# New orders of TensorE, ScalarE, VectorE and GpSimd work, and a new PSUM bank plan, in a four-stage audio network

**Profile.** One profiled execution on the slowest core, in us unless ns is written; L12 is line 12 of the kernel. 1 busy time (PEld: TensorE's weight loads), 2 busy tenths in 40 slices (PEclk: granted clock), 3 DMA queues, 4 the chain that ended last, 5 costly groups with the idle time before them and its releaser, 6 DMA issues.

```text
span 136.2 us, 3833 instructions
## 1 busy us (share of the span) xinstructions
PE 131.4 (96%) x1514; PEld 80.8 (59%) x1514; DVE 91.1 (67%) x237; ACT 84.8 (62%) x174; POOL 29.8 (22%) x45
## 2 busy tenths in 40 slices
PE   6999999999999999999999999999999999999991
PEld 6644666898555875554665533657654676446550
DVE  0105777999449985545685526899993999857662
ACT  3048886546579534528999058999997788136010
POOL 5000066999915202260000002200000400000000
PEclk9999999999999999999999999999999999999999
DMA  4999000000000000000000000000000000000113
GB/s 124 316 427 442 34 0 5 0 5 5 2 2 0 5 0 5 0 0 0 0 5 0 5 0 7 0 5 0 5 2 5 0 0 5 0 0 2 54 54 108
DMA packets 1601, 5.55 MB, mean 41 GB/s; under 512 B 176, under 2 KB 816, under 8 KB 1456
## 3 DMA queue, kind: packets, MB, share of 16 engines
q1 hardware_dynamic: 1584, 5.31, 10.5%
HBM read 4.57 MB, written 0.74 MB: 39 GB/s over the span
## 4 chain that ended last, share of the span: by engine, by line
PE 88%; DMA 4%; ACT 3%; DVE 1%; SPq 1%; issue 1%
PE psum L515 8%; PE psum L368 8%; PE psum L661 8%; PE psum L647 5%; PE psum L495 5%; PE psum L687 4%; DMA X<-xblk 4%; PE psum L527 3%; PE psum L327 3%; PE psum L402 3%; PE psum L505 3%; PE psum L669 2%; PE psum L680 2%; PE psum L454 2%; PE psum L345 2%; PE psum L624 2%
## 5 line engine op out<-in xcount | busy, mean ns | idle before, releaser
L1068 ACT ACTIVATE e<-psum,W 128x360 f32<-128x360 f32 x16 | 8.5, 558 | 9.1 <-PE psum L661 9.1
L661 PE MATMUL psum<-hid,W 128*64 128x360 f32 x64 | 13.6, 477 | 0.0
L1294 POOL TENSOR_TENSOR xl<-x,xh 128x360 fp32r<-128x360 f32 x4 | 3.5, 886 | 45.4 <-DVE xh L1492 45.1
L368 PE MATMUL psum<-sq,W 128*128 128x360 f32 x32 | 12.7, 487 | 0.2 <-ACT sq L937 0.2
L1515 DVE TENSOR_SCALAR hid<-psum 128x360 f32<-128x360 f32 x17 | 8.6, 528 | 5.9 <-PE psum L505 5.9
L515 PE MATMUL psum<-hid,W 128*64 128x360 f32 x64 | 12.3, 485 | 0.0
L943 ACT ACTIVATE rstd<-psum,eps 128x360 f32<-128x360 f32 x20 | 11.2, 558 | 1.8 <-PE psum L368 1.3
L937 ACT ACTIVATE sq<-psum 128x360 f32<-128x360 f32 x16 | 7.5, 467 | 7.1 <-PE psum L345 4.9
L1705 DVE TENSOR_TENSOR ge<-psum,e 128x360 f32<-128x360 f32 x16 | 7.8, 527 | 6.0 <-PE psum L669 3.6
L1697 DVE TENSOR_SCALAR hid<-psum,W 128x360 f32<-128x360 f32 x21 | 11.6, 583 | 0.4 <-PE psum L650 0.4
L1385 DVE TENSOR_TENSOR x<-psum,rstd 128x360 f32<-128x360 f32 x16 | 8.4, 530 | 4.1 <-ACT rstd L947 3.9
(11 more groups left out here) (212 smaller groups left out, 304.1 us busy)
## 6 DMA issues: line engine op xcount, KB each, us to landing
W<-wpack SPq DMA_DIRECT2D x1, 2410.0 KB, 11.8
X<-xblk SPq DMA_DIRECT2D x4, 368.0 KB, 5.3
out<-X SPq DMA_DIRECT2D x4, 180.0 KB, 1.9
W<-wpack SPq DMA_DIRECT2D x1, 387.0 KB, 6.5
W<-wpack SPq DMA_DIRECT2D x1, 193.5 KB, 2.4
```

The source lines that it names most:

```text
L368: mm(ps(t), w("mean"), sq[:, c, :], start=True, stop=True).then_inc(full(t), 1)
L661: last = mm(ps(t, half[j]), w("eW2", x * D, D), hid[:, c % 2, h * EX + x, :], start=True, stop=True)
L1068: f(e2[:, c % 2, i, :], ps(t), ACT.Relu, bias=w("eb2", i % 2, 1)).then_inc(free(t), 1)
```

**Old kernel.**

| what | before |
|---|---|
| time, median of 3 runs | 138.04 us (137.99 to 139.95) |
| the profiled execution's own time | 137.98 us |
| its span in the trace | 136.2 us |
| TensorE (PE) busy | 131.4 us, 96% |
| VectorE (DVE) busy | 91.1 us, 67% |
| ScalarE (ACT) busy | 84.8 us, 62% |
| GpSimd (POOL) busy | 29.8 us, 22% |
| PE's share of the chain that ended last | 88% |
| granted TensorE clock | 1.00 in every stretch |

**Computes.**

```python
h = tok(x)                                    # patches @ W + b, then a layer norm
h = h + attn(layernorm(h))                    # softmax attention, batch norm, relu, + x
h = h + ffn(layernorm(h))                     # argmax router, 32 small experts of width 16
h = h + phase_attn(layernorm(h))              # tanh/cos/sin phases, causal linear attention
h = h + gated_mlp(layernorm(h))               # shared MLP + 4 experts, top-2 softmax gates

# ffn:       idx = argmax(x @ router_w.T + router_b); relu(relu(x @ W1[idx] + b1[idx]) @ W2[idx] + b2[idx])
# gated_mlp: shared(x) + sum over the two best experts of weight * expert(x)
```

**Patch.** The instructions that compute are the same, but for four products on still data (`keep_busy`) that are dropped between the attention and the batch norm. The order of calls changes on TensorE, ScalarE, VectorE and GpSimd, and the list of tiles of each PSUM bank with them. TensorE's whole order:

```diff
@@ -713,8 +713,8 @@
             variance(0, 2)
             centre(1, h0, 0)
             variance(0, 3)
+            fold_values()
             centre(1, h0, 1)
-            fold_values()
             variance(1, 0)
             centre(1, h0, 2)
             variance(1, 1)
@@ -742,70 +742,69 @@
             weigh(1)
             weigh(2)
             weigh(3)
-            keep_busy(("cen2", 1), 4)
+            router_bias(1)
+            router_bias(0)
+            centre_early(0)
             bn_average()
-            centre_early(0)
             centre_early(1)
             centre_early(2)
             centre_early(3)
             centre_late(0)
-            router_bias(0)
             centre_late(1)
             variance(2, 0)
+            variance(2, 1)
             centre_late(2)
-            variance(2, 1)
             centre_late(3)
             router_logits(0)
             variance(2, 2)
             variance(2, 3)
             hidden_tokens(0, 0)
+            router_logits(1)
+            router_bias(2)
             router_bias(3)
-            router_bias(1)
-            router_bias(2)
-            router_logits(1)
             one_hot_rows(0)
             router_logits(2)
+            router_logits(3)
+            hidden_route(0, 0)
             hidden_tokens(0, 1)
-            hidden_route(0, 0)
             hidden_tokens(0, 2)
             hidden_route(0, 1)
-            router_logits(3)
-            routed_out(0, 0)
-            one_hot_rows(1)
+            hidden_tokens(0, 3)
             hidden_route(0, 2)
             hidden_tokens(1, 0)
+            hidden_route(0, 3)
+            one_hot_rows(1)
+            routed_out(0, 0)
+            hidden_route(1, 0)
             hidden_tokens(1, 1)
-            hidden_route(1, 0)
             hidden_tokens(1, 2)
+            hidden_tokens(1, 3)
             hidden_route(1, 1)
+            hidden_route(1, 2)
+            hidden_route(1, 3)
             routed_out(0, 1)
             routed_out(1, 0)
-            hidden_tokens(0, 3)
-            hidden_tokens(1, 3)
-            hidden_route(0, 3)
-            hidden_route(1, 2)
-            hidden_route(1, 3)
+            routed_out(0, 2)
             routed_out(1, 1)
-            routed_out(0, 2)
+            routed_out(0, 3)
             routed_out(1, 2)
-            routed_out(0, 3)
             one_hot_rows(2)
             routed_out(1, 3)
-            one_hot_rows(3)
             centre(3, h2, 0)
             hidden_tokens(2, 0)
-            hidden_tokens(3, 0)
+            variance_and_centre(3, 0, h2, 1)
             hidden_route(2, 0)
-            variance_and_centre(3, 0, h2, 1)
-            hidden_route(3, 0)
             hidden_tokens(2, 1)
+            one_hot_rows(3)
             variance(3, 1)
-            routed_out(2, 0)
             hidden_route(2, 1)
             hidden_tokens(2, 2)
+            hidden_tokens(3, 0)
             hidden_tokens(3, 1)
+            hidden_route(3, 0)
             hidden_route(2, 2)
             hidden_route(3, 1)
+            routed_out(2, 0)
             encode_first(0)
             encode_first(1)
             values_pair(0)
@@ -813,18 +812,18 @@
             encode_second(1)
             hidden_tokens(2, 3)
             hidden_tokens(3, 2)
+            hidden_tokens(3, 3)
             hidden_route(2, 3)
-            hidden_tokens(3, 3)
             hidden_route(3, 2)
-            routed_out(2, 1)
+            hidden_route(3, 3)
             routed_out(3, 0)
             scores_pair(0)
+            routed_out(3, 1)
+            routed_out(2, 1)
+            retrieve_pair(0)
             routed_out(2, 2)
-            routed_out(3, 1)
-            retrieve_pair(0)
+            centre(4, h3, 0)
             routed_out(2, 3)
-            centre(4, h3, 0)
-            hidden_route(3, 3)
             routed_out(3, 2)
             variance_and_centre(4, 0, h3, 1)
             centre(3, h2, 2)
@@ -834,94 +833,94 @@
             gate_logits(0)
             variance(3, 3)
             gate_logits(1)
-            shared_first(0)
             expert_first(0, 0)
             expert_first(0, 1)
-            expert_first(0, 2)
             encode_first(2)
             values_pair(1)
             encode_first(3)
+            shared_first(0)
             encode_second(2)
-            shared_second(0)
             encode_second(3)
             expert_first(1, 0)
             expert_first(1, 1)
-            expert_first(0, 3)
+            shared_second(0)
             expert_first(1, 2)
             expert_second(0, 0)
+            expert_second(0, 2)
             expert_second(1, 0)
-            expert_second(0, 2)
+            expert_second(1, 2)
             scores_pair(1)
-            expert_first(1, 3)
+            expert_first(0, 2)
             shared_second(1)
             retrieve_pair(1)
-            expert_second(1, 2)
+            expert_first(0, 3)
+            expert_first(1, 3)
+            centre(4, h3, 2)
             expert_second(0, 1)
-            centre(4, h3, 2)
+            variance_and_centre(4, 2, h3, 3)
             gate_rows(0)
             gate_rows(1)
-            variance_and_centre(4, 2, h3, 3)
-            expert_second(1, 1)
+            variance(4, 3)
             gate_spread(0, 0)
-            variance(4, 3)
+            gate_spread(0, 2)
+            gate_spread(0, 1)
             gate_spread(1, 0)
             gate_spread(1, 2)
-            gate_spread(0, 2)
-            gate_spread(0, 1)
-            expert_second(1, 3)
+            shared_third(0)
+            expert_second(0, 3)
             gate_logits(2)
-            expert_second(0, 3)
+            expert_second(1, 1)
             gate_logits(3)
-            shared_first(1)
+            expert_third(0, 0)
             expert_first(2, 0)
             expert_first(2, 1)
+            expert_first(2, 2)
+            gate_spread(1, 1)
+            gate_spread(1, 3)
+            gate_spread(0, 3)
+            expert_third(0, 2)
+            shared_third(1)
+            expert_second(1, 3)
+            expert_second(2, 0)
+            expert_second(2, 2)
+            expert_third(1, 0)
+            expert_third(1, 2)
+            expert_third(0, 1)
+            expert_third(1, 1)
+            expert_third(0, 3)
+            expert_third(1, 3)
+            shared_first(1)
             expert_first(3, 0)
+            expert_first(3, 1)
             shared_second(2)
-            expert_first(2, 2)
+            expert_first(2, 3)
             shared_second(3)
-            expert_first(3, 1)
             expert_first(3, 2)
             expert_first(3, 3)
-            expert_first(2, 3)
-            expert_second(2, 0)
-            shared_third(0)
-            shared_third(1)
+            gate_rows(2)
+            gate_rows(3)
             expert_second(3, 0)
-            expert_third(0, 0)
-            expert_third(0, 2)
-            expert_third(1, 0)
-            expert_second(2, 2)
-            expert_second(3, 2)
-            expert_third(0, 1)
-            expert_third(1, 2)
             expert_second(2, 1)
-            gate_spread(1, 1)
-            gate_spread(1, 3)
-            gate_rows(2)
-            gate_spread(0, 3)
-            gate_rows(3)
-            expert_second(3, 1)
-            expert_third(1, 1)
-            expert_third(0, 3)
             expert_second(2, 3)
+            gate_spread(3, 0)
+            gate_spread(3, 2)
             gate_spread(2, 0)
-            gate_spread(3, 0)
+            gate_spread(3, 1)
+            gate_spread(3, 3)
             gate_spread(2, 2)
             gate_spread(2, 1)
-            gate_spread(3, 2)
-            gate_spread(3, 1)
-            gate_spread(3, 3)
             gate_spread(2, 3)
-            expert_third(1, 3)
+            expert_second(3, 2)
             shared_third(2)
+            expert_second(3, 1)
             shared_third(3)
             expert_third(2, 0)
             expert_second(3, 3)
-            expert_third(3, 0)
             expert_third(2, 2)
             expert_third(2, 1)
+            expert_third(3, 0)
+            expert_third(2, 3)
             expert_third(3, 2)
-            expert_third(2, 3)
             expert_third(3, 1)
             expert_third(3, 3)
 
```

The lists of the PSUM banks, the ScalarE order, the GpSimd order and the VectorE order change likewise; of VectorE's, the part of the second group's gates:

```diff
-            gate_bias(1)
             gate_max(1)
-            gate_shift(1)
-            gated(0, 1)
             expert_space(2)
             expert_out(2, 0, 0)
-            expert_out(2, 0, 1)
-            expert_space(3)
-            expert_out(3, 0, 1)
+            gate_shift(1)
             gate_sum(1)
-            expert_out(2, 1, 1)
-            expert_out(2, 2, 1)
-            expert_out(3, 0, 0)
-            expert_out(3, 1, 1)
             gate_inverse(1)
+            split4_hi(3)
+            gated(0, 3)
             gate_share(1)
+            expert_out(2, 1, 0)
             top_share(1)
             top_marks(1)
             top_ranks(1)
-            expert_out(2, 3, 1)
-            expert_out(3, 3, 0)
             top_rank(1)
+            gated(1, 1)
```

(338 more changed lines are left out.)

**Effect.** Change in run time: -0.7%.

The kernel went from 138.35 us to 137.10 us (medians of 14 runs each). The ratio of the two is 0.993, with a 95% interval of 0.991 to 0.9951; by the ratio the gain is 0.97 us, between 0.68 and 1.25 us. It is small, but clear of the noise.

A forecast was written before the change was run, and what follows sets the result against it. The prediction took TensorE to bound the kernel, busy 131.4 of 136.2 us. Savings of 1.7 and 0.4 us made 2.1 us at best; a third lost to new waits left 1.3 us, so 136.7 us, range 135.5 to 138.1 us.

The forecast's parts named there:

- Ten fewer changes of shape at 0.16 to 0.20 us: From batch norm to last product, changes of shape fall from about 75 to about 65, at 0.17 us each: 1.7 us.
- All of it on the path while TensorE has no gaps: Behind the batch norm, the whole 1.7 us from fewer changes of shape shortens the kernel, as TensorE has no gaps.
- New waits of 0.8 us, a third of the 2.1 us: New waits take a third of the 2.1 us, as VectorE is busy 12.15 of 15 us where gates are made.
- The router biases in the batch norm's wait, 0.4 us: Two router biases, about 0.2 us each, move into TensorE's wait for the deviation until 37.12 us, saving 0.4 us.
- dropping the idle products itself gives nothing: Around the batch norm, removing TensorE's 1.09 us of idle products was claimed to save no time by itself.
- The way to the other side: TensorE waits 3 us as VectorE makes second-group gates before chunk 3's expert evacuations: about 139.7 us; over 2% slower: chance 0.04.

**Why the prediction came out right, and which of its steps were wrong.**

The forecast was 136.7 us, in a range of 135.5 to 138.1, from three terms: fewer changes of shape (-1.7 us), the router biases moved into the batch norm's wait (-0.4 us), new waits (+0.8 us). The kernel took 137.10 us, by the ratio 0.97 us less than before. The direction and the range held. A change of shape is a product that has another shape on the array (whole, column half, row half or quarter) than the one ahead of it.

**The main cause is the regrouping of TensorE's products behind the batch norm: fewer changes of shape, less the waits that the new order brought.** With the batch norm's stretch put back as it was and all else of the change kept, the kernel still took 0.9947 of the time before (0.9928 to 0.9966), 0.73 us of the 0.97 us gained. That this part comes from the changes of shape is read from the traces, as no run took back the regrouping alone: the work is the same, 9 changes fewer at 0.17 us are 1.5 us, and the trace kept 0.68 - 0.05 = 0.63 us behind the first router logits, so that waits and the like took 0.9 us. Shorter waits can't have paid for it: TensorE's idle time from there to the last VectorE instruction grew from 0.42 to 0.74 us. Between the first router logits and the second gate logits, with the batch norm's stretch put back, TensorE has the very products of before and five changes fewer, and its busy time was 42.71 us against 43.58 us. The second products of the small experts alone, in 10 runs instead of 12, took 0.32 us less in the changed kernel's chain of waits.

*Ten fewer changes of shape at 0.16 to 0.20 us.* The count was right: 94 before, 84 after in the traces (the forecast's "about 75 and 65" behind the batch norm were 81 and 71, the same ten). The price holds in the rows: with tiny products of another shape put between runs, and nothing reordered, a group's first four instructions took 0.53 us instead of 0.35 us. The times of whole kernels bound it less closely: 22 changes with 16 tiny products cost 4.3 us, and 16 tiny products without a change 2.8 us, so that a change is worth 0.07 us if the tiny products cost the same in both, and 0.20 us if those of the other shape cost nothing. The Trainium skill, TensorEngine Tiling (Array Packing), Key Properties, says that changing the tiling mode, and not just the tile, drains TensorE. The trace agrees: a change of shape cost 0.18 us, and the first products of the two row halves, two tiles of one shape, started within 0.01 us of each other.

*All of it on the path while TensorE has no gaps.* This step failed. TensorE has few gaps because its products stand close behind their operands and the evictions of their banks, and moving one in order to group it moves it against those. With five calls of the kernel before moved so that seven changes of shape vanished, and the other engines' orders kept, the kernel took 141.23 us against 138.03: TensorE waited 0.99 us for a one-hot vector, 0.82 us for a gated product and 0.72 us for an eviction. With eight calls of the new order moved and 15 changes added, it took 142.83 us, over twice what 15 changes cost. In the one trial of grouping with the other engines' orders left alone, grouping didn't pay.

*New waits of 0.8 us, a third of the 2.1 us.* Under-sized: 2.1 - 0.97 = 1.1 us went. The third stood on no row, so that the sum came within 0.4 us is in part luck. The forecast put the waits in the last stretch because VectorE is full there. Most of them are there, but the one that was followed is ScalarE's: from the second gate logits to the end the new order has 33 - 29 = 4 changes of shape fewer, worth 0.7 us, and took 50.90 us against 50.85. One of the savings can be followed: before, a shared product stood between two groups of encoder products; with the groups together two changes went, 0.34 us, but the second group then waited 0.15 us for ScalarE's tanh and took 0.52 us for its first pair instead of 0.29 us, 0.38 us in all. The same move in the kernel before, with four others, made a wait of 0.72 us. The last attention products lost 0.23 us. And a variance product of the third layer norm was issued 0.40 us after the one-hot products ahead of it, where another whole-array product follows such products within 0.13 us; it started at 61.39 us, just behind the VectorE eviction that ends at 60.71 + 0.53 = 61.24 us in the bank that it takes over. These are 0.9 us of the 1.1; the rest was not traced to single places.

*The router biases in the batch norm's wait, 0.4 us.* The size fits: undone on its own the stretch grew by 0.47 us in the trace and the kernel by 0.24 us (about 0 to 0.6). But the step said that TensorE waits there for the deviation until 37.12 us, and it didn't: four early centrings fill the time, and it was idle for 0.17 us before and 0.39 us after. And of the 0.64 us that the two traces differ by in this stretch, 0.35 us stand in two VectorE steps of the deviation that were shorter after (0.17 + 0.31 us in place of 0.33 + 0.50 us); they were as short with the stretch put back, so that is not the biases' doing, and its cause stays open. The step "dropping the idle products itself gives nothing" was off the point: the 1.09 us that they took ahead of the average is the very time in which the two biases and one early centring are now done, 0.39 + 0.80 us.

*The way to the other side*: a stand-still of TensorE before the gates of the second group because VectorE does them in one block, for 139.7 us, didn't come. The last stretch, from the second gate logits to the end, cost 0.05 us more than before, not 3 us.

**What to carry to other kernels.**

Where TensorE sets the end and its products differ in how much of the array they use, count the changes of shape as work: some 0.17 us each here, by the rows. But price a regrouping by each moved product's operand and bank, not by the count; five moves that ignored this lost some 4.4 us in waits to gain 1.2 us, both estimates at 0.17 us for a change.

When one part of a change is undone, look in the trace for waits that only the undone version has: here an idle product's bank added 0.50 us and would have turned the verdict.

**What the runs showed that had not been expected.**

A product of one column costs far more than its column. In the shape of its neighbours it cost 0.16 us each, since it stands in one row half and sets the pairs of products in the two halves apart; in another shape, with two changes, it cost 0.37 us in its place (85.35 - 84.46 = 0.89 us from one group to the next, where the second group of the changed kernel takes 0.35 + 0.17 = 0.52 us).

TensorE's busy time alone is a poor measure of a change: it fell from 131.4 to 130.1 us here, where the kernel gained 0.97 us, but rose by only 0.5 us, to 131.9 us, in the kernel of the five moved calls that took 3.2 us more. The Trainium skill, Trainium Kernel Development and Optimization, Performance Expectations, calls matmul busy time a bad metric for how close a kernel is to roofline, because matmuls are pipelined; no run here measured that closeness.
